# Input loaded ahead of the weights, and 64 keys in the second layer's first tile: a two-layer attention kernel on eight cores

## The chip, the cores and the metric

The kernel runs on the 8 cores of one Trainium2 chip. Every core does its own share and none waits for another. The time is that of the slowest core, in microseconds (us), as the device measures it. It is 140.41 us in the median of three runs (140.02 to 140.51).

## The reference, cut to what matters

The input is `x`, 4 sequences of 1024 tokens with 128 features. It is normalised, and then goes two ways: through one small attention (16 heads of 8, causal blocks of 32 tokens) and through a network of two layers, whose output gates the first.

```python
xn = _layernorm(x, axis=-1)
s = _L0_attn_ref(xn, L0_attn_Wqkv, L0_attn_Wout)
g = _silu(_L0_ffn_ref(xn, ...))        # two layers
x = x + s * g

def _layer(x, wqkv, qs, ksc, wo, lg, lb, w1, b1, w2, b2):
    h = shift_token(x)                 # half of the features from the token before
    q, k, v = split(h @ wqkv)          # 8 heads of 64
    q = l2norm(q) * qs; k = l2norm(k) * ksc
    q, k = rotary_xpos(q, k)
    o = local_attention(q, k, v)       # own window of 64 tokens and the one before
    x = x + o @ wo
    h = shift_token(x)
    h = layernorm(h) * lg + lb
    a, g = split(h @ w1 + b1)
    return x + (a * gelu(g)) @ w2 + b2
```

## The kernel before

Each core takes half a sequence and the tokens ahead of it that two layers of local attention reach back to: 640 tokens, with the features on the partitions. They are five tiles of 128 per layer, so the stream has ten tiles; tiles 0 to 4 are the first layer and 5 to 9 the second. The input comes in three chunks of 128, 256 and 256 tokens (`ICHUNKS`, line 51).

All work is written as small steps (`q_project:1`, `exps:7`), and each engine does its steps in the order of a list that is written out by hand: `PE_STEPS` (line 113), `ACT_STEPS` (136), `DVE_STEPS` (157) and `POOL_STEPS` (179). PE is TensorE, ACT ScalarE, DVE VectorE and POOL GpSimd. Steps wait for one another by semaphores, and an engine that waits holds up everything behind the step on its list. `B_...` (lines 84 to 110) gives each TensorE step its PSUM bank, and `take` (line 490) waits until the readers of what lay in the bank before are done. SyncE issues the loads in the order of lines 441 to 456: constants, chunk 0, the q and k weights, vectors, two halves of the position tables (`ltab`), chunks 1 and 2, the v weights, then all else. Steps with the name `warm` are matmuls whose result nobody reads.

The start of a chunk c: `n_centre:c` (517) subtracts the mean by a matmul with `centre_w`, `n_square`, `n_variance`, `n_logarithm` and `n_inverse` (791 to 805) give the scale, and `n_scale` (988) writes the normalised chunk to `X`. `n_shift` (807), on ScalarE, writes it to `R[0]`, with the upper 64 partitions moved by one token. `input_high` and `input_low` (1049, 1058), on VectorE, split `R[0]` into a rounded part and a rest; `wqkv_high` and `wqkv_low` (826, 1002) do so with the three parts of the weights. `project` (602) multiplies both by three matmuls of 512 columns. Tiles 0 and 5 need fewer queries (`NARROW`, line 48); there `q_project` (610) takes the unsplit values by matmuls at full precision.

After a projection of q or k, ScalarE squares it (850, 855) and VectorE sums the squares (1076, 1081) and multiplies it with the two tables of positions (1064, 1086). GpSimd adds the two products (1260, 1272) and scales them by the inverse norm (1265, 1277). TensorE turns the result (633, 640), ScalarE copies it to `qT` and `kT` (885, 893), and `scores` (647), the first matmuls of which read `lmask`, multiplies the two. `maxima`, `subtract`, `p_turn`, `exps`, `values`, `normalise`, `o_turn`, `o_copy`, `output` and `x_add` complete the attention of a tile. Steps beginning with `f_` are the second half of a layer by chunks, and those beginning with `a_` are the small attention: `a_project`, `a_multiply` (993) and `a_rotate` (1241) make its q and k, `a_expand` (1248) spreads k over heads, and `a_out_turn` and `a_out_project` (590, 596) are its last matmuls. `tables:0` to `tables:3` (1225) multiply the position tables by the scales of a layer, on GpSimd; 0 and 1 are the q and k tables of the first layer, 2 and 3 those of the second, which are made in place.

Of the kernel before, what the change touches and what calls it, by code (L numbers as in the profile page):

```python
# [101 lines left out]
B_S = (7, 0, 2, 0, 3, 5, 7, 6, 5, 1, 6, 4, 5, 1, 7, 1, 0, 2, 3, 1)
B_PT = (1, 5, 2, 0, 2, 4, 0, 2, 7, 2, 0, 7, 0, 1, 0, 5, 7, 2, 3, 5)
B_O = (1, 0, 3, 2, 3, 7, 0, 5, 6, 5)
B_OT = (1, 0, 7, 2, 4, 0, 4, 5, 3, 7)
B_Y = (2, 6, 1, 0, 4, 3, 4, 4, 1, 7)

B_FSTAT = (0, 2, 5, 4, 1, 7)
B_FUP = (7, 2, 1, 6, 3, 0, 7, 6, 3, 7, 1, 7, 3, 2, 6, 0, 7, 3)
B_FY = (0, 0, 3, 6, 6, 0)  # L110
# [3 lines left out]
    warm:0 warm:1 warm:2 warm:3 n_centre:0 warm:4 n_variance:0 warm:5 warm:6 warm:7 warm:8 warm:9 warm:10 warm:11  # L114
    warm:12 warm:13 warm:14 warm:15 warm:16 warm:17 warm:18 k_project:0 q_project:0 n_centre:1 n_centre:2
    n_variance:1 n_variance:2 a_project:0 a_project:1 a_project:2 a_values:0 a_project:3 a_project:4 a_project:5
    a_project:6 a_project:7 q_project:1 k_project:1 k_project:2 q_project:2 q_project:3 a_project:8 k_project:3
    q_turn:0 v_project:0 v_project:1 k_turn:0 a_project:9 a_project:10 q_turn:1 v_project:2 k_project:4 k_turn:1
    scores:0 a_project:11 v_project:3 a_values:1 q_project:4 p_turn:0 scores:1 p_turn:1 q_turn:2 q_turn:3 k_turn:2
    values:0 v_project:4 k_turn:3 scores:2 o_turn:0 scores:3 p_turn:2 k_turn:4 p_turn:3 output:0 values:1 q_turn:4  # L120
    p_turn:4 p_turn:5 o_turn:1 scores:4 a_scores:0 values:2 output:1 p_turn:6 p_turn:7 o_turn:2 f_centre:0
    a_turn:0 values:3 f_variance:0 a_output:0 output:2 o_turn:3 a_scores:1 f_ups:0 f_ups:1 f_ups:2 output:3
    a_scores:2 p_turn:8 a_out_turn:0 p_turn:9 f_down:0 f_centre:1 values:4 q_project:5 f_variance:1 k_project:5
    q_project:6 a_turn:1 k_project:6 o_turn:4 f_ups:3 f_ups:4 output:4 f_ups:5 q_turn:5 f_centre:2 a_values:2
    a_values:3 f_down:1 f_variance:2 k_turn:5 a_output:1 v_project:5 v_project:6 scores:5 q_project:7 k_turn:6
    k_project:7 q_turn:6 f_ups:6 f_ups:7 f_ups:8 a_out_turn:1 scores:6 p_turn:10 k_project:8 f_down:2 a_turn:2
    q_project:8 p_turn:11 a_out_project:0 v_project:7 p_turn:12 p_turn:13 values:5 k_project:9 v_project:8
    values:6 q_turn:7 k_turn:7 q_project:9 v_project:9 scores:7 o_turn:5 a_output:2 q_turn:8 k_turn:8 o_turn:6
    output:5 scores:8 output:6 a_values:4 q_turn:9 k_turn:9 p_turn:14 p_turn:15 p_turn:16 scores:9 f_centre:3
    values:7 p_turn:17 f_variance:3 p_turn:18 o_turn:7 values:8 p_turn:19 output:7 values:9 f_ups:9 o_turn:8  # L130
    f_ups:10 f_ups:11 a_scores:3 output:8 o_turn:9 f_down:3 f_centre:4 output:9 a_scores:4 f_variance:4 f_centre:5
    a_turn:3 a_out_project:1 f_variance:5 a_turn:4 a_output:3 a_out_turn:2 f_ups:12 a_output:4 f_ups:13 f_ups:14
# [4 lines left out]
    n_square:0 n_logarithm:0 n_inverse:0 n_shift:0 wqkv_high:0 wqkv_high:1 q_square:0 k_square:0 n_square:1  # L137
    n_square:2 wqkv_high:2 n_logarithm:1 n_inverse:1 n_logarithm:2 n_inverse:2 n_shift:1 n_shift:2 norm_floor:0
    norm_log:0 q_square:1 k_square:1 norm_inverse:0 masks:0 norm_floor:1 norm_log:1 q_square:2 q_copy:0 k_square:2
    norm_inverse:1 v_copy:0 v_copy:1 q_square:3 k_square:3 norm_floor:2 norm_log:2 q_copy:1 v_copy:2 k_copy:0  # L140
    k_copy:1 norm_inverse:2 wqkv_high:3 norm_floor:3 norm_log:3 wqkv_high:4 wqkv_high:5 norm_inverse:3 k_square:4
# [1231 lines left out]
```

## Time and profile before

| | before |
|---|---|
| median of 3 runs | 140.41 us (140.02 to 140.51) |
| profiled execution | 140.66 us |
| its span, slowest core (core 3) | 138.9 us |
| spans of the eight cores | 134.9 to 138.9 us |
| TensorE busy, matmuls | 126.8 us, 91% |
| VectorE busy | 110.8 us, 80% |
| ScalarE busy | 90.3 us, 65% |
| GpSimd busy | 59.2 us, 43% |

The span runs from the first to the last instruction of a core; 1.76 us of the execution lie outside it. Busy time counts instructions from start to end. Consecutive instructions of one engine overlap a little, and the ends of matmuls are modelled, so the steps from one start to the next say more than the durations. An engine that is idle costs time only when something that ends last waits for it.

### The profile page before, as it was taken

The page shows a single profiled execution, that of the slowest core. Times are in us where ns is not written, and L with a number is a line of the kernel's source. Part 1 is how long each engine was busy: PE and PEld are TensorE (multiplying, and loading weights), DVE is VectorE, ACT ScalarE, POOL GpSimd, SP SyncE. Part 2 cuts the span into 40 slices and gives each one's busy share as a digit, 9 for nine tenths or more (in the row PEclk, how much of TensorE's full clock was granted, in tenths as well). Part 3 has the DMA queues.
Part 4 walks back from the last instruction along what each step waited for, and adds up shares of the span by engine and source line. Part 5 has one row for each costly group of instructions (what it writes and reads, how often), then busy time and mean ns, then how long its engine had stood idle before and what let it go on. Part 6 is the DMA issues. An engine that isn't in the chain of part 4 may idle for free.

```text
span 138.9 us, 4574 instructions; the slowest of 8 cores (134.9 to 138.9 us)
## 1 busy us (share of the span) xinstructions
PE 126.8 (91%) x1690; PEld 103.5 (75%) x1690; DVE 110.8 (80%) x252; ACT 90.3 (65%) x206; POOL 59.2 (43%) x67
## 2 busy tenths in 40 slices
PE   5695699998999999999998989999999999989970
PEld 5593478766887989798686858778789888967760
DVE  1063996999999799699898989999999756674683
ACT  3161965999683535695499679868645487269950
POOL 2045455999989960022128363447990000000000
PEclk9999969999999999999999999999999999999998
DMA  3799994051021020000000040004300000000001
GB/s 42 256 269 315 296 287 185 2 117 38 5 58 26 20 62 0 5 0 5 2 0 5 0 111 11 0 0 107 92 5 0 5 0 5 0 5 0 7 24 57
DMA packets 5621, 8.41 MB, mean 61 GB/s; under 512 B 608, under 2 KB 3040, under 8 KB 5600
## 3 DMA queue, kind: packets, MB, share of 16 engines
q1 hardware_dynamic: 5600, 8.12, 21.0%
q8 instruction: 14, 0.23, 0.6%
q14 instruction: 7, 0.06, 0.1%
...
## 4 chain that ended last, share of the span: by engine, by line
PE 75%; DVE 8%; issue 5%; ACT 4%; POOL 3%; DMA 2%; SPq 0%; DVEq 0%; ACTq 0%; POOLq 0%
PE ps L497 59%; PE ps L506 16%; DMA x_in<-in_xT 2%; DVE lsplit L1061 1%; DVE R L1179 1%; POOL kr L1275 1%; ACT gel L947 1%; DVE nt L1084 1%; POOL qr L1263 1%; DVE kcos L1095 1%; DVE ksin L1093 1%; POOL kr L1280 1%; DVE hid L1170 1%; DVE A_OUT L1195 1%; DVE vexp L1032 1%
## 5 line engine op out<-in xcount | busy, mean ns | idle before, releaser
L497 PE MATMUL ps<-wqkv,lsplit 128*128 128x512 f32 x84 | 25.2, 425 | 2.5 <-issue 1.7
L497 PEld LDWEIGHTS ps<-wqkv,lsplit 128*128 128x128 f32 x84 | 14.7, 192 | 6.5 <-issue 2.9
L1263 POOL TENSOR_TENSOR qr<-qcos,qsin 128x512 f32<-128x512 f32 (+2 forms) x10 | 11.4, 1144 | 13.4 <-DVE qcos L1074 13.4
L908 ACT ACTIVATE pT<-ps 128x512 f32<-128x512 f32 (+2 forms) x20 | 10.2, 546 | 8.7 <-PE ps L506 6.4
L1275 POOL TENSOR_TENSOR kr<-kcos,ksin 128x512 f32<-128x512 f32 x10 | 13.2, 1320 | 5.9 <-DVE kcos L1095 5.9
L497 PE MATMUL ps<-fh,w 128*128 128x256 f32 (+7 forms) x72 | 13.3, 328 | 0.1
L786 ACT ACT_TABLE_LOAD x10 | 12.8, 1283 | 0.9 <-PEq L1365 0.7
L1102 DVE TENSOR_REDUCE smax<-ps 128x4 f32<-128x512 f32 (+2 forms) x20 | 11.8, 615 | 0.7 <-PE ps L497 0.7
L1112 DVE TENSOR_TENSOR prob<-ps,smax 128x512 f32<-128x512 f32 (+2 forms) x20 | 11.8, 618 | 0.3
L497 PEld LDWEIGHTS ps<-fh,w 128*128 128x128 f32 (+1 forms) x72 | 10.3, 178 | 1.4 <-issue 0.5
L1269 POOL TENSOR_TENSOR qr<-qr,rnorm 128x512 f32<-128x512 f32 (+2 forms) x10 | 9.6, 957 | 3.3 <-ACT rnorm L876 3.3
L497 PE MATMUL ps<-oT,wo 128*128 128x128 f32 (+2 forms) x80 | 11.0, 280 | 0.0
L1280 POOL TENSOR_TENSOR kr<-kr,rnorm 128x512 f32<-128x512 f32 x10 | 10.4, 1045 | 1.0 <-ACT rnorm L876 0.8
L853 ACT ACTIVATE sq<-ps 128x512 f32<-128x512 f32 (+2 forms) x10 | 5.4, 541 | 8.1 <-PE ps L497 8.1
L497 PEld LDWEIGHTS ps<-oT,wo 128*128 128x128 f32 x80 | 9.9, 191 | 0.8 <-issue 0.4
L506 PE MATMUL ps<-const,prob 128*128 128x128 f32 x70 | 10.5, 278 | 0.0
L497 PE MATMUL ps<-V,pT 128*64 128x65 f32 (+1 forms) x160 | 10.3, 225 | 0.0
L497 PE MATMUL ps<-kT,qT 64*64 64x128 f32 (+1 forms) x288 | 9.4, 269 | 0.0
L497 PEld LDWEIGHTS ps<-VB,pT 128*64 128x64 f32 x128 | 8.1, 137 | 1.7 <-issue 1.6
L1254 POOL TENSOR_TENSOR kexp<-kR,const 128x512 f32<-128x512 f32 (+1 forms) x5 | 4.5, 911 | 10.8 <-PE ps L497 10.8
L497 PEld LDWEIGHTS ps<-V,pT 128*64 128x64 f32 (+1 forms) x160 | 8.9, 134 | 0.3 <-issue 0.3
L497 PE MATMUL ps<-VB,pT 128*64 128x65 f32 x128 | 9.1, 224 | 0.0
...
## 6 DMA issues: line engine op xcount, KB each, us to landing
...
wqkv_in<-in_wqkv SPq DMA_DIRECT2D x6, 256.0 KB, 7.4
...
```

The costliest lines, as they stand in the source:

```text
L497: return nc.tensor.matmul(out_, l, r, start=start, stop=stop, skip_group_check=True)
L506: return nc.tensor.matmul(out_, in_, unit, is_transpose=True, start=True, stop=True, skip_group_check=True)
L786: act.add_instruction(mybir.InstLoadActFuncSet(name=nc.get_next_instruction_name(), engine=mybir.EngineType.Activation, act_func_set_id=wh ...
L853: nc.scalar.activation(sq[:, 0, 0:q_width(i)], ps[:, B_Q[i], 0:q_width(i)], ACT.Square).then_inc(l_qsq, 1)
L908: nc.scalar.activation(pT[:, grp, 0:q_chunks(i) * P], ps[:, B_PT[n], 0:q_chunks(i) * P], ACT.Exp).then_inc(l_exp[grp], 1)
L1102: v.tensor_reduce(smax[:, i % 2, PAIRS * grp:PAIRS * grp + nc_], ps[:, B_S[2 * i + grp], 0:nc_ * P].rearrange("p (s k) -> p s k", s=nc_), ...
L1112: v.tensor_tensor(prob[:, i % 2, grp, 0:nc_ * P].rearrange("p (s k) -> p s k", s=nc_), ps[:, B_S[2 * i + grp], 0:nc_ * P].rearrange("p (s ...
L1254: g.tensor_tensor(kexp[:, t % 2, 0:n * P].rearrange("p (b h k) -> p b h k", b=n, h=INGRP), tile(kR, t)[:, P - w:P].rearrange("p (b k) -> p ...
L1263: g.tensor_tensor(qr[:, i % 2, 0:q_width(i)], qcos[:, 0:q_width(i)], qsin[:, 0:q_width(i)], ALU.add).then_inc(l_qadd, 1)
L1269: g.tensor_tensor(q, q, rnorm[:, i % 2, q_norms(i)].unsqueeze(2).broadcast_to([P, q_heads(i), HD]), ALU.mult).then_inc(l_qn, 1)
L1275: g.tensor_tensor(kr[:, i % 2, :], kcos[:], ksin[:], ALU.add).then_inc(l_kadd, 1)
L1280: g.tensor_tensor(hd(kr[:, i % 2, :]), hd(kr[:, i % 2, :]), rnorm[:, i % 2, HEADS:2 * HEADS].unsqueeze(2).broadcast_to([P, HEADS, HD]), AL ...
```

## The change

- Chunk 0 of the input is loaded by ScalarE's queue, as that engine's first instruction. SyncE loads chunks 1 and 2 straight after the constants, ahead of the weights and tables.
- The split of chunk 0 (`input_high:0`, `input_low:0`) reads the normalised `X` itself and moves the upper 64 partitions by one token as it goes, in two operations each. It waits for `n_scale:0` and no longer for `n_shift:0`.
- Tile 5, the first of the second layer, has keys for its last 64 tokens alone. `k_project:5` becomes two matmuls at full precision on unsplit values, 64 rows by 256 columns each; `k_square`, `k_sum`, `k_multiply`, `k_add`, `k_scale` and `k_turn` work on 256 columns instead of 512, and `k_copy` puts the two halves in place. A row of the k table is added for it.
- The subtraction that makes `centre_w` becomes a step of its own, `centre:0`, behind `zeros:0`. `zeros` clears two more columns.
- All four lists and all banks are written anew. Three `warm` steps are added. `tables:2` stands third on GpSimd's list, before the steps that write ones.

```diff
@@ lists (heads of the new ones)
 PE_STEPS:
+    warm:0 warm:1 warm:2 warm:3 warm:4 n_centre:0 warm:5 n_variance:0 n_centre:1 n_centre:2 warm:6 n_variance:1
+    warm:7 n_variance:2 q_project:0 warm:8 warm:9 warm:10 k_project:0 warm:11 warm:12 warm:13 warm:14 warm:15
+    warm:16 warm:17 warm:18 q_project:1 k_project:1 q_project:2 a_project:0 a_project:1 a_project:2 a_values:0
+    warm:19 warm:20 warm:21 v_project:0 a_project:3 a_project:4 a_project:5 a_project:6 a_project:7 a_project:8
+    k_turn:0 k_project:2 v_project:1 v_project:2 q_turn:0 k_project:3 k_project:4 scores:0 v_project:3 q_project:3
...
-    f_ups:15 f_ups:16 f_ups:17 f_down:4 a_out_turn:3 a_out_project:2 f_down:5 a_out_turn:4 a_out_project:3
-    a_out_project:4
+    a_output:3 a_output:4 f_ups:12 f_ups:13 f_ups:14 f_ups:15 f_ups:16 f_ups:17 f_down:4 a_out_turn:3 a_out_turn:4
+    f_down:5 a_out_project:3 a_out_project:4
 ACT_STEPS:
+    n_square:0 n_logarithm:0 n_inverse:0 n_square:1 n_shift:0 n_square:2 wqkv_high:0 wqkv_high:1 n_logarithm:1
+    n_logarithm:2 n_inverse:1 n_inverse:2 q_square:0 n_shift:1 k_square:0 n_shift:2 norm_floor:0 norm_log:0
+    norm_inverse:0 wqkv_high:2 k_square:1 q_square:1 q_square:2 v_copy:0 norm_floor:1 norm_log:1 masks:0 k_copy:0
 DVE_STEPS:
+    constants:0 zeros:0 centre:0 n_scale:0 input_high:0 input_low:0 wqkv_low:0 wqkv_low:1 n_scale:1 n_scale:2
+    q_sum:0 input_high:1 input_low:1 q_multiply:0 input_high:2 k_sum:0 input_low:2 k_multiply:0 wqkv_low:2
+    a_spread:0 q_sum:1 a_multiply:0 a_multiply:1 a_multiply:2 k_sum:1 a_multiply:3 a_multiply:4 a_multiply:5
+    q_multiply:1 k_multiply:1 a_multiply:6 a_multiply:7 q_multiply:2 k_sum:2 a_multiply:8 k_multiply:2 maxima:0
 POOL_STEPS:
-    k_add:3 k_scale:3 q_add:4 k_add:4 k_scale:4 a_expand:0 a_expand:1 q_scale:4 tables:2 a_rotate:4 a_rotate:5
-    tables:3 a_expand:2 a_expand:3 a_expand:4 q_add:5 q_add:6 q_scale:5 k_add:5 k_scale:5 k_add:6 k_scale:6
+    tables:0 tables:1 tables:2 value_ones:0 sum_ones:0 q_add:0 k_add:0 a_rotate:0 k_scale:0 q_scale:0 a_rotate:1
+    a_rotate:2 q_add:1 k_add:1 q_scale:1 q_add:2 k_scale:1 k_add:2 q_scale:2 k_scale:2 k_add:3 q_add:3 q_scale:3
...
+    q_add:8 q_scale:7 k_add:8 q_scale:8 k_scale:8 a_expand:3 k_add:9 q_add:9 q_scale:9 a_expand:4 k_scale:9
@@ SyncE and ScalarE, loads
-            load_x(0)
+            for c in range(1, NCH):
+                load_x(c)
             load_wqkv(0)
             load_wqkv(1)
             sp.dma_start(vecs[:], a["vecs"]).then_inc(vecs_in, 16)
             load_ltab(0)
             load_ltab(1)
-            for c in range(1, NCH):
-                load_x(c)
...
+            nc.scalar.dma_start(cols(x_in, ICHUNKS[0]), cols(a["xT"], ICHUNKS[0])).then_inc(x_loaded[0], 16)
             load_set(EXP_AND_LN)
@@ keys of tile 5
+        def k_rows(i):
+            return P // 2 if i == TILES else P
...
             def k_project(i):
                 take(B_K[i], (l_ksq, i + 1), (l_kmul, i + 1))
-                project(i, 1, B_K[i], l_k)
+                if i == TILES:
+                    L, w = i // TILES, k_width(i)
+                    pe.wait_ge(wqkv_loaded[3 * L + 1], 16)
+                    pe.wait_ge(f_x, NCH * (L - 1) + 1)
+                    for r in range(P // k_rows(i)):
+                        last = mm(ps[64 * r:64 * r + 64, B_K[i], 0:w], R[2 * L][:, P - k_rows(i):P],
+                                  wqkv_in[:, INNER + w * r:INNER + w * r + w])
+                    last.then_inc(l_k, 1)
+                else:
+                    project(i, 1, B_K[i], l_k)
...
-                for c in range(PAIRS):
+                for c in range(k_width(i) // P):
                     last = turn(ps[:, B_KT[i], c * P:(c + 1) * P], kr[:, i % 2, c * P:(c + 1) * P])
@@ split of chunk 0
+            def moved(t):
+                return [(t[0:64, 0:P], X[0:64, 0:P]), (t[64:P, 1:P], X[64:P, 0:P - 1])]
             def input_high(n):
                 L, c = n // NCH, n % NCH
+                if n == 0:
+                    dve.wait_ge(zeros_made, 1)
+                    dve.wait_ge(n_x, 1)
+                    last = [v.tensor_copy(hi, x) for hi, x in moved(lsplit[0][:, 0])][-1]
+                    last.then_inc(l_hi, 1)
+                    return
```

## Rows read from the trace of the kernel before

**Rows 1.** Spans of the cores, us, and granted TensorE clock: cores 3, 6.

```profile
core 3: 138.9 us, clock 0.983
...
core 6: 134.9 us, clock 0.977
```

**Rows 2.** Timeline of TensorE, start of `scores:0` on core 3 and core 6.

```profile
32.35 0.30 PE L497 MATMUL ps<-lmask,ident_bf 64*64 64x256 bf16 x4 [0.37 <-ACT kT L900]
...
28.43 0.33 PE L497 MATMUL ps<-lmask,ident_bf 64*64 64x256 bf16 x4 [0.17 <-issue]
```

**Rows 3.** Chain of waits of core 3, its beginning: start, us, what.

```profile
0.74 0.37 SPq L441
...
1.17 3.37 DMA x_in<-in_xT
```

**Rows 4.** Timeline of core 3, 0 to 24 us: start, us, engine, line.

```profile
1.63 0.89 SPq L435 DMA_DIRECT2D wqkv_in<-in_wqkv  x2
...
4.67 0.77 PE L497 MATMUL ps<-x_in,centre_w 128*128 128x128 f32 x2 [1.45 <-DMA x_in<-in_xT]
...
7.76 0.63 ACT L810 ACTIVATE R<-X 64x128 f32<-64x128 f32 x2 [0.35 <-DVE X L991]
...
8.41 1.15 ACT L829 ACTIVATE wqkv<-wqkv_in 128x512 fp32r<-128x512 f32 x2
...
10.34 0.89 POOL L1236 TENSOR_TENSOR lrot<-ltab,vecs 128x320 f32<-128x320 f32 x1 [0.46 <-DMA ltab<-in_ltab]
...
11.88 0.94 PE L497 MATMUL ps<-wqkv,lsplit 128*128 128x512 f32 x3 [1.50 <-issue]
...
15.64 0.47 ACT L800 ACTIVATE sq<-ps,floor 128x256 f32<-128x256 f32 x1 [0.23 <-PE ps L497]
...
17.80 1.71 ACT L810 ACTIVATE R<-X 64x256 f32<-64x256 f32 x4 [0.43 <-DVE X L991]
...
20.93 3.40 PE L497 MATMUL ps<-wqkv,lsplit 128*128 128x512 f32 x12
```

**Rows 5.** Windows of core 3: busy time of the engines, PEclk, DMA share, GB/s.

```profile
18.00:20.00 2.00, 2.00 (x6) 1.54 (x6) 1.99 (x10) 1.89 (x6) 0.88 (x3) 0.53 0.99 294
...
66.00:82.00 16.00, 14.73 (x210) 11.42 (x205) 14.54 (x33) 12.21 (x29) 7.67 (x8) 1.00 0.03 8
```

**Rows 6.** Timeline of core 3, VectorE, 17 to 36 us.

```profile
18.36 0.38 DVE L1000 TENSOR_TENSOR rot<-ps,arot 128x32 f32<-128x32 f32 x3
...
22.93 0.69 DVE L1079 TENSOR_REDUCE nt<-sq 128x8 f32<-128x512 f32 x1 [0.92 <-ACT sq L853]
...
23.53 0.68 DVE L1072 TENSOR_TENSOR qsin<-ps,lrot 128x512 f32<-128x512 f32 x1
```

**Rows 7.** Timeline of core 3, GpSimd, 22 to 106 us.

```profile
25.40 1.30 POOL L1263 TENSOR_TENSOR qr<-qcos,qsin 128x512 f32<-128x512 f32 x1
...
50.87 1.04 POOL L1254 TENSOR_TENSOR kexp<-kR,const 128x512 f32<-128x512 f32 x1 [0.96 <-PE ps L497]
```

**Rows 8.** Timeline of core 6, TensorE, 3 to 8 us: `n_centre:0`.

```profile
3.54 0.77 PE L497 MATMUL ps<-x_in,centre_w 128*128 128x128 f32 x2 [0.31 <-DMA x_in<-in_xT]
```

**Rows 9.** DMA issues of core 3, 2.1 to 2.6 us: KB, us to landing.

```profile
wqkv_in<-in_wqkv SPq DMA_DIRECT2D x1, 256.0 KB, 4.8
```

**Rows 10.** Timeline of core 3, 62 to 84 us: a subtraction alone, beside GpSimd.

```profile
66.56 0.43 DVE L1061 TENSOR_TENSOR lsplit<-R,lsplit 128x256 fp32r<-128x256 f32 x1
...
80.01 1.04 POOL L1280 TENSOR_TENSOR kr<-kr,rnorm 128x512 f32<-128x512 f32 x1 [0.77 <-ACT rnorm L876]
...
80.03 1.30 DVE L1061 TENSOR_TENSOR lsplit<-R,lsplit 128x256 fp32r<-128x256 f32 x1
```

**Rows 11.** Groups of VectorE by line and shape: busy us, mean ns, idle before.

```profile
L1084 DVE TENSOR_REDUCE nt<-sq 128x8 f32<-128x512 f32 x10 | 6.8, 676 | 0.0
...
L1079 DVE TENSOR_REDUCE nt<-sq 128x4 f32<-128x256 f32 x1 | 0.4, 411 | 0.0
```

**Rows 12.** Timeline of core 3, 118 to 139 us: the last gate product.

```profile
135.20 0.29 DVE L1190 TENSOR_TENSOR A_OUT<-A_OUT,R 128x128 f32<-128x128 f32 x1 [0.15 <-ACT A_OUT L847]
```

More of the change, by code:

```diff
@@ L102 @@
[L102 to L110, printed above, removed]
-PE_STEPS = """
[L114 to L132, printed above, removed]
-    f_ups:15 f_ups:16 f_ups:17 f_down:4 a_out_turn:3 a_out_project:2 f_down:5 a_out_turn:4 a_out_project:3
-    a_out_project:4
@@ new lines @@
+B_WARM = (0, 0, 0, 0, 0, 1, 0, 3, 5, 5, 5, 2, 2, 2, 2, 2, 2, 2, 2, 3, 3, 3)
+B_CENTRE = (0, 2, 1)
+B_VAR = (1, 0, 3)
+B_APROJ = (0, 5, 6, 7, 0, 6, 5, 0, 6, 0, 2, 1)
+B_ASCORE = (1, 0, 1, 0, 2)
+B_AV = (7, 4, 1, 5, 0)
+B_APT = (6, 2, 6, 2, 6)
+B_AO = (5, 7, 1, 2, 6)
+B_AOT = (7, 0, 3, 6, 0)
+B_AS = (6, 4, 5, 6, 0)
+B_Q = (4, 1, 2, 4, 1, 2, 3, 1, 3, 7)
+B_K = (3, 4, 7, 5, 0, 2, 0, 4, 0, 5)
+B_V = (3, 1, 4, 3, 7, 6, 3, 2, 4, 6)
+B_QT = (0, 5, 3, 2, 5, 1, 6, 4, 2, 4)
+B_KT = (3, 7, 6, 2, 1, 2, 1, 1, 3, 3)
@@ L135 @@
 """
 ACT_STEPS = """
[L137 to L141, printed above, removed]
@@ L156 @@
+    f_gate:9 f_gate:10 f_gate:11 o_copy:9 f_square:4 a_exps:3 f_logarithm:4 f_square:5 f_inverse:4 a_exps:4
+    f_move:4 f_logarithm:5 f_inverse:5 f_move:5 f_gate:12 f_gate:13 f_gate:14 f_gate:15 f_gate:16 gate_tanh:0
+    f_gate:17 a_out_turned:3 a_out_turned:4 a_kept:3 a_kept:4 gate_tanh:1 gate_tanh:2
 """
 DVE_STEPS = """
-    constants:0 zeros:0 n_scale:0 input_high:0 input_low:0 wqkv_low:0 wqkv_low:1 q_multiply:0 k_sum:0 k_multiply:0
-    wqkv_low:2 q_sum:0 n_scale:1 a_spread:0 n_scale:2 a_multiply:0 a_multiply:1 a_multiply:2 input_high:1
@@ L178 @@
+    normalise:9 f_hidden:9 a_maxima:4 a_subtract:4 f_hidden:10 x_add:9 f_hidden:11 f_scale:4 f_scale:5
+    a_normalise:3 f_add:3 a_normalise:4 f_hidden:12 f_hidden:13 f_hidden:14 gate_product:0 f_hidden:15 gate:0
+    f_hidden:16 f_hidden:17 f_add:4 f_add:5 gate_product:1 gate_product:2 gate:1 gate:2
 """
 POOL_STEPS = """
-    value_ones:0 sum_ones:0 tables:0 tables:1 q_add:0 k_add:0 a_rotate:0 a_rotate:1 a_rotate:2 a_rotate:3
-    q_scale:0 k_scale:0 q_add:1 k_add:1 q_scale:1 q_add:2 k_scale:1 k_add:2 q_add:3 q_scale:2 k_scale:2 q_scale:3
@@ L186 @@
+    k_add:4 k_scale:3 k_scale:4 q_add:4 a_rotate:3 q_scale:4 a_rotate:4 a_expand:0 a_expand:1 tables:3 a_expand:2
+    a_rotate:5 q_add:5 q_add:6 k_add:5 q_scale:5 k_add:6 k_scale:5 k_scale:6 q_scale:6 k_add:7 q_add:7 k_scale:7
+    q_add:8 q_scale:7 k_add:8 q_scale:8 k_scale:8 a_expand:3 k_add:9 q_add:9 q_scale:9 a_expand:4 k_scale:9
 """
@@ L421, in table_width @@
         def table_width(L, which):
-            return (TILES + (L == 1 and which == 0)) * HD
+            return (TILES + (L == 1)) * HD
         def values_ready(i):
@@ L985, in zeros @@
                 v.memset(R[0][64:P, 0:1], 0.0)
+                for part in range(2):
+                    v.memset(lsplit[0][64:P, part, 0:1].bitcast(F32), 0.0)
                 v.memset(R[1][64:P, WIN:WIN + 1], 0.0).then_inc(zeros_made, 1)
@@ L1060, in input_low @@
                 dve.wait_ge(l_hi, n + 1)
+                if n == 0:
+                    last = [v.tensor_tensor(lo, x, hi.bitcast(F32), ALU.subtract) for (lo, x), (hi, _) in zip(
+                        moved(lsplit[0][:, 1]), moved(lsplit[0][:, 0]))][-1]
+                    last.then_inc(l_split, 1)
+                    return
                 v.tensor_tensor(cols(lsplit[L][:, 1], split_chunk(n)), cols(R[2 * L], split_chunk(n)), cols(lsplit[L][:, 0], split_chunk(n)).bitcast(F32),
@@ L1197, in gate @@
                 v.tensor_tensor(cols(x_in, FCHUNKS[-1][c]), cols(x_in, FCHUNKS[-1][c]), cols(A_OUT, FCHUNKS[-1][c]), ALU.add).then_inc(g_out, 1)
-            steps = dict(constants=constants, zeros=zeros, n_scale=n_scale,
+            steps = dict(constants=constants, centre=centre, zeros=zeros, n_scale=n_scale,
                          a_multiply=a_multiply, wqkv_low=wqkv_low,
```

132 lines of the change are left out of this document (72 added, 60 removed).

## The prediction

> **What bounds the kernel now.** I began with the spans of the eight cores, because the time is that of the slowest, and beside them the start of the first score matmul (`scores:0`) on each. The reader is to see two columns that move together. Core 6 starts `scores:0` at 28.43 us and ends at 134.9; core 3 starts it at 32.35 and ends at 138.9 [rows 1, 2]. Over the eight cores the difference of the two runs only from 105.8 to 106.6 us. So a microsecond that is won ahead of `scores:0`, with the same work left, is a microsecond at the end. The second half transmits; it does not absorb.
>
> So I read the start of core 3. The chain of waits begins with the load of chunk 0, 3.37 us long [rows 3]. In the timeline the first statistics matmul starts at 4.67, the shift of the normalised chunk at 7.76, the rounding of the weights at 8.41, and the first projection at 11.88. The next projection starts at 20.93: chunks 1 and 2 are loaded behind weights and tables, their logarithm is at 15.64 and their shift at 17.80 [rows 4]. Between 18 and 20 us TensorE is at the lower of its two clock levels (granted clock 0.53, nearly all of it at 1.2 GHz), after sparse work, and it moves only 6 matmuls there [rows 5].
>
> From then on VectorE is the pace: its 512-column operations follow each other every 0.60 us from 22.93 on, each 0.68 long with overlap, and its last wait for long is the 0.92 us ahead of 22.93 [rows 6]. GpSimd starts `q_add:1` at 25.40 and goes on without a pause [rows 7]. I therefore count the gain on VectorE, at equal work done.
>
> **The change, part by part.** Times are those of the profiled run, 138.9 us of span and 140.66 in all, 0.25 above the median of the three runs; I take the gain off the median.
>
> Chunk 0 from ScalarE's queue. SyncE issues the constants at 0.74 and chunk 0 after that, at 1.17 [rows 3]. If only the issue slot of 0.43 is saved, `n_centre:0` starts at 4.24 instead of 4.67. The nearest row on the other side is core 6, where the same load lets it start at 3.54 [rows 8]. I take 3.9, between the two, 0.8 earlier. ScalarE's own issue costs nothing, as that engine has nothing to do before the square that follows `n_centre:0`. The Trainium skill, "DMA: Bandwidth & Descriptors", section "Issuing engines are not separate DMA queues", speaks against more: DMAs of several engines run on the same DMA engines and only the issue time is saved. By that rule the start is 4.24 and my forecast 137.3.
>
> Chunk 0 split from X. The chain from `n_centre:0` to X is unchanged, 3.09 us (4.67 to 7.76), so X stands at 7.0. The split no longer waits for the shift on ScalarE (0.63), which leaves the chain. It becomes four half-height operations instead of two; they run while ScalarE rounds the weights. ScalarE now does the shift (0.63), one square of chunk 2 (about 0.35, under the 0.47 of a logarithm of that width) and both roundings (1.15): done at 9.1 [rows 4]. The k weights land in time: they took 4.8 us from the second issue of the pair that begins at 1.63 [rows 4, 9], and 256 KB put ahead of them cost 0.9 us at the 294 GB/s of [rows 5], so 7.8. `wqkv_low:1` then ends between 9.8 and 10.4, and `k_project:0` starts at about 10.1, where it was 11.88.
>
> Chunks 1 and 2 ahead of the weights. They are there long before ScalarE gets to them. After 9.1 it needs four steps of at most 0.47 (two logarithms, two inverses, 1.75), the square of q (0.35) and one shift of 0.85 (half of 1.71) [rows 4]: the shift of chunk 1 ends at 12.05, that of chunk 2 at 13.4. The split of chunk 1 is a copy of about 0.3 and a subtraction of 0.43 if nothing disturbs it [rows 10], so `q_project:1` could start at 12.8.
>
> Then the price. The tables land later (10.34 becomes about 11.4 for the second [rows 4]), and GpSimd now does `tables:2` at once, two more operations of about 0.89. So its table work fills 9.4 to about 15, just where VectorE splits chunks 1 and 2. What that may cost is in [rows 10], where the same subtraction is 0.43 us alone, and 1.30 when GpSimd starts an operation 0.02 earlier. Five operations are exposed (two splits of two, and `wqkv_low:2`): between 0 and about 0.7 each, 0 to 3.2 in all. The Trainium skill, "SBUF — State Buffer", section "Who interferes with whom", says that a VectorE instruction with two SBUF inputs waits for the whole of a GpSimd instruction that reads SBUF. The 1.30 agrees; by that rule each of the five waits, the lead is 0.4 and the time 139.2.
>
> From the split of chunk 1 to the point before `q_multiply:1`, VectorE has six operations of 512 columns at 0.60, six of 256 at about 0.37, and five narrow ones, 1.0 together (three take 0.38) [rows 6, 11]: 6.8. That ends at 12.8 + 6.8 + 0.2 for small waits, 19.8, if nothing contends; at 23.0 with the whole price, which is also later than anything else in the way. I take 20.8, near the lower end, as the operations that read PSUM lie between the exposed ones. Before, `q_multiply:1` began at 23.53 [rows 6]. After has one sum more done (0.60) and two multiplications less (0.75), so the lead is 23.53 - 20.8 - 0.15 = 2.6 us, with ends 0.4 and 3.6. GpSimd does not hold it back: from a landing at 11.4 it has four table operations at 0.89 and then ten others (the ones, the sums and scales of tile 0, three rotations), which I estimate at half of a wide sum's 1.30 each, together 10 us. So `q_add:1` starts near 21.4 against 25.40 [rows 7].
>
> 64 keys in the second layer's first tile. The sum of squares and the two multiplications on VectorE fall from 676 to 411 ns each [rows 11], three of them 0.8 us in all; GpSimd and ScalarE save as well, TensorE two transposes. In 66 to 82 us TensorE is at 14.73 of 16 us and VectorE at 14.54 [rows 5], so only part of it can be on the path: 0 to 0.8, I take 0.5. `k_project:5` itself stays four short matmuls against three long ones, no difference. It no longer needs rounded weights or the split; what it does need, `f_x`, is what `q_project:5` beside it needs already.
>
> The tail. `a_out_project:2` and `a_out_turn:4` move ahead of `f_down:5`. The last gate product waited 0.15 us for ScalarE's copy of the last projection [rows 12], and the turn's evacuation no longer lies between. 0 to 0.4, I take 0.3.
>
> Orders anew are costed at nothing beyond these: the same steps, and the difference of the two columns in [rows 1, 2] says that what follows `scores:0` runs at a fixed length. Cover for the later weights of the second layer is ample. If the new order of the second half were worse, its price is the third rival.
>
> Sum: 2.6 + 0.5 + 0.3 = 3.4; 140.41 - 3.4 = 137.0 us.
>
> **The rivals.** First, nothing contends: lead 3.6, the other terms at their ends (0.8, 0.4): 140.41 - 4.8 = 135.6. For it: the delay of [rows 10] needs a GpSimd operation that has just begun. Against it: three tables back to back.
>
> Second, the start comes only in part. Either every exposed split waits, or TensorE again falls to its lower level after the sparse stretch that now lies near 15 to 20 us, and VectorE waits for it as it did (0.92) [rows 6]. That leaves a lead of 0.4 or of 1.7, and with the other two terms 139.2 or 137.9: about 138.5.
>
> Third, the later half gives the lead back. `a_expand:3` and `a_expand:4` now stand ahead of `k_scale:9` on GpSimd, 1.04 us each [rows 7]; if TensorE then stands at `k_turn:9`, up to 2.1 of 3.4 is lost: 139.1. Against it: TensorE now does four turns and one `values` before it.
>
> Fourth, slower. `tables:2` and the ones stand ahead of `q_add:0` on GpSimd, and `q_add:1` follows 10 us behind the landing of the second table. `tables:2` is then done (1.8 saved) and one rotation is still to do (0.7), so GpSimd is level with before when `q_add:1` starts at 26.5. With 0.8 won elsewhere the whole is slower by 0.7 us when it starts at 28.0, that is with a landing at 18.0 instead of 11.4; at 18.3 the time is 141.4. Against it: the table moved behind 256 KB only.
>
> Fifth, the change does not do what it says: chunks 1 and 2 share the DMA engines with all else and land hardly earlier. Then only the keys and the tail are left, 0.6 or so: 139.8.
>
> **How the numbers follow.** Forecast 0.45 (own range 136.0 to 138.0), first rival 0.18, second 0.14, third 0.08, fifth 0.08, fourth 0.07. The range reaches from under the first rival, 135.0, to above the third, 139.5; the fourth and fifth are left out. A difference of about 0.5% (0.7 us) is what a measurement of this kernel can tell from none. Faster by more than that: 0.45 + 0.18 + 0.14 + 0.08 = 0.85; within it 0.08; slower 0.07.
>
> **What would show it.** Right: `n_centre:0` at 3.5 to 4.3, `k_project:0` near 10, `q_project:1` at 12.8 to 14.5, `q_multiply:1` at 20 to 22 on the slowest core, and span less `scores:0` longer than 106 by about the moved work, 2.4 us. Splits near 1.3 us against 0.4 would show the second rival, a granted clock of half between 15 and 24 too. Wrong: VectorE standing still for the tables after 14 us, TensorE idle at `k_turn:9`, or a longer stretch between 66 and 82.

## The result, and the profile after

The changed kernel takes 135.57 us in the median of four runs (134.90 to 136.28), against 140.22 (139.75 to 140.51) for the kernel before on the same chip: a ratio of 0.967, 95% interval 0.961 to 0.973. That is 4.65 us less; 3.4 were forecast. The profiled execution took 136.28 us, with a span of 134.5. Medians, ratios and means below leave out the executions in which the cores of one die ran at a lower granted clock, or which took over 1.5% longer than the fastest of the same kernel.

The spans first, as before. Core 6, the fastest then [rows 1], is the slowest now; core 3, the slowest then, gains 6.3 us:

```profile
core 3: 132.6 us, clock 0.993
core 4: 134.1 us, clock 0.994
...
core 6: 134.5 us, clock 0.993
```

The timeline of core 6 after, by the rows that answer to [rows 2, 4, 6, 7]: start, us, engine, line, operation, and in brackets the idle time before it with what ended it.

```profile
0.73 0.40 ACTq L984 DMA_DIRECT2D x_in<-in_xT  x1
...
3.85 0.80 PE L508 MATMUL ps<-x_in,centre_w 128*128 128x128 f32 x2 [0.20 <-DVE centre_w L1008]
...
9.33 1.27 ACT L849 ACTIVATE wqkv<-wqkv_in 128x512 fp32r<-128x512 f32 x2 [1.30 <-DMA wqkv_in<-in_wqkv]
...
11.43 0.94 PE L508 MATMUL ps<-wqkv,lsplit 128*128 128x512 f32 x3
...
13.07 0.64 DVE L1095 CAST lsplit<-R 128x256 fp32r<-128x256 f32 x1 [0.32 <-ACT R L830]
13.74 0.86 DVE L1105 TENSOR_TENSOR lsplit<-R,lsplit 128x256 fp32r<-128x256 f32 x1
...
14.74 2.31 PE L508 MATMUL ps<-wqkv,lsplit 128*128 128x512 f32 x9 [0.49 <-DVE lsplit L1105]
...
21.04 0.68 DVE L1116 TENSOR_TENSOR qsin<-ps,lrot 128x512 f32<-128x512 f32 x1
...
22.40 1.30 POOL L1308 TENSOR_TENSOR qr<-qcos,qsin 128x512 f32<-128x512 f32 x1
...
26.74 0.30 PE L508 MATMUL ps<-lmask,ident_bf 64*64 64x256 bf16 x4 [0.53 <-DVE rot L1029]
```

ScalarE stands 1.30 us for the weights here, and `k_project:0` starts at 11.43. On core 4 it starts at 11.27 with no such wait. On the other six cores it starts at 9.35 to 9.73, and `q_multiply:1` (21.04 here) at 18.8 to 19.5. What cores 4 and 6 have in common is TensorE's pace in the statistics. Core 4, `n_centre:0` and the two matmuls of `n_variance:1`:

```profile
4.02 0.80 PE L508 MATMUL ps<-x_in,centre_w 128*128 128x128 f32 x2 [0.38 <-DVE centre_w L1008]
...
8.01 1.06 PE L508 MATMUL ps<-sq,mean_w 128*128 128x256 f32 x2
```

and the same pair on core 0:

```profile
6.81 0.60 PE L508 MATMUL ps<-sq,mean_w 128*128 128x256 f32 x2
```

1.06 us against 0.60, and the same 1.06 on core 6. The window's granted clock reads 1.00 on all three. TensorE had paused on both slow cores ahead of `n_centre:0`, 0.38 and 0.20 us, for `centre_w` and so for the constants; on core 0 it ran through from its first matmul. The new list has the statistics of all three chunks ahead of `k_project:0`, so their slower pace delays it.

The windows of core 6 after, as in [rows 5]:

```profile
14.00:16.00 2.00, 1.51 (x9) 1.13 (x8) 2.00 (x6) 0.44 (x2) 2.00 (x3) 1.00 1.00 295
...
18.00:20.00 2.00, 2.00 (x13) 1.82 (x13) 1.92 (x7) 1.19 (x4) 1.90 (x3) 1.00 1.02 332
...
66.00:82.00 16.00, 15.68 (x147) 11.68 (x145) 14.40 (x33) 13.96 (x31) 7.02 (x9) 1.00 0.04 10
```

TensorE keeps its upper level (granted clock 1.00 in place of 0.53), and VectorE, which had stood nearly still at 12 to 14 us on core 3 before (0.03 of 2.00 busy), is full from 14 on.

Where the gain lies is read at points where both kernels have done much the same: `q_multiply:1`, and the writes of `f_add` to `R`. VectorE on core 3 before, then on core 6 after, at `f_add:0`, `f_add:1` and `f_add:2`:

```profile
65.03 0.85 DVE L1179 SCALAR_TENSOR_TENSOR R<-ps,vecs,R 64x192 f32<-64x192 f32 x2 [0.22 <-PE ps L497]
...
77.80 0.98 DVE L1179 SCALAR_TENSOR_TENSOR R<-ps,vecs,R 64x256 f32<-64x256 f32 x2
...
88.81 0.71 DVE L1179 SCALAR_TENSOR_TENSOR R<-ps,vecs,R 64x128 f32<-64x128 f32 x2
```

```profile
62.27 0.84 DVE L1224 SCALAR_TENSOR_TENSOR R<-ps,vecs,R 64x192 f32<-64x192 f32 x2
...
73.68 0.98 DVE L1224 SCALAR_TENSOR_TENSOR R<-ps,vecs,R 64x256 f32<-64x256 f32 x2 [0.51 <-PE ps L508]
...
84.77 0.72 DVE L1224 SCALAR_TENSOR_TENSOR R<-ps,vecs,R 64x128 f32<-64x128 f32 x2
```

Between the two slowest cores the 4.4 us of span divide so: 23.53 - 21.04 = 2.49 up to `q_multiply:1`; 41.50 - 41.23 = 0.27 from there to `f_add:0`; 12.77 - 11.41 = 1.36 to `f_add:1`; and 61.10 - 60.82 = 0.28 to the end. From `q_multiply:1` on, 1.91 of the 4.4 are won. Not all of that is the change. From `f_add:1` to `f_add:2` core 3 took 11.01 before, and core 1 took 11.02, where the other six took 10.33 to 10.34. So 0.68 of the 1.91 is time that core 3 had lost there and six cores had not; why these two lost it stays open.

### The profile page after: what moved, and what is told of

It is laid out like the page before. It is cut to its first block, busy times and chain, and to the rows that moved or that the text cites. A ratio compares the mean times of both kernels' runs of the same rounds, so it can differ in the third digit from the quotient of the medians.

```text
span 134.5 us, 4587 instructions; the slowest of 8 cores (132.3 to 134.5 us)
## 1 busy us (share of the span) xinstructions
PE 126.9 (94%) x1695; PEld 102.0 (76%) x1695; DVE 109.8 (82%) x256; ACT 89.2 (66%) x206; POOL 57.9 (43%) x67
## 4 chain that ended last, share of the span: by engine, by line
PE 79%; DVE 8%; issue 4%; ACT 4%; DMA 2%; DVEq 0%; ACTq 0%
PE ps L508 61%; PE ps L517 17%; DMA const<-in_const 2%; ACT L806 1%; DVE kcos L1140 1%; DVE rot L1029 1%; DVE lsplit L1105 1%; DVE hid L1215 1%; DVE R L1224 1%; ACT sq L820 1%; ACT R L830 1%; DVE ksin L1138 1%; DVE lsplit L1095 1%; DVE vexp L1061 1%; DVE nt L1128 1%
## 5 line engine op out<-in xcount | busy, mean ns | idle before, releaser
L508 PE MATMUL ps<-wqkv,lsplit 128*128 128x512 f32 x81 | 23.4, 416 | 0.5 <-DVE lsplit L1105 0.5
L1308 POOL TENSOR_TENSOR qr<-qcos,qsin 128x512 f32<-128x512 f32 (+2 forms) x10 | 11.4, 1143 | 17.6 <-DVE qcos L1118 17.5
L508 PEld LDWEIGHTS ps<-wqkv,lsplit 128*128 128x128 f32 x81 | 13.6, 188 | 4.5 <-issue 1.5
L1320 POOL TENSOR_TENSOR kr<-kcos,ksin 128x512 f32<-128x512 f32 (+1 forms) x10 | 12.7, 1270 | 3.7 <-DVE kcos L1140 3.7
L508 PEld LDWEIGHTS ps<-fh,w 128*128 128x128 f32 (+1 forms) x72 | 10.4, 178 | 2.8 <-issue 2.1
L1326 POOL TENSOR_TENSOR kr<-kr,rnorm 128x512 f32<-128x512 f32 (+1 forms) x10 | 9.9, 1002 | 2.3 <-ACT rnorm L896 2.3
L937 ACT ACTIVATE oT<-ps 128x512 f32<-128x512 f32 (+2 forms) x10 | 5.5, 547 | 6.4 <-PE ps L517 6.4
L508 PE MATMUL ps<-mean_w 128*128 128x128 f32 x44 | 8.3, 337 | 1.1 <-DVE mean_w L1003 1.1
L508 PEld LDWEIGHTS ps<-mean_w 128*128 128x128 f32 x44 | 7.4, 241 | 2.3 <-DVE mean_w L1003 1.1
```

The lines of the kernel that those rows point to most:

```text
L508: return nc.tensor.matmul(out_, l, r, start=start, stop=stop, skip_group_check=True)
L937: nc.scalar.activation(oT[:, 0:q_width(i)], ps[:, B_OT[i], 0:q_width(i)], ACT.Copy).then_inc(l_oT, 1)
L1308: g.tensor_tensor(qr[:, i % 2, 0:q_width(i)], qcos[:, 0:q_width(i)], qsin[:, 0:q_width(i)], ALU.add).then_inc(l_qadd, 1)
L1320: g.tensor_tensor(kr[:, i % 2, 0:k_width(i)], kcos[:, 0:k_width(i)], ksin[:, 0:k_width(i)], ALU.add).then_inc(l_kadd, 1)
L1326: g.tensor_tensor(k, k, rnorm[:, i % 2, k_norms(i)].unsqueeze(2).broadcast_to([P, k_heads(i), HD]), ALU.mult).then_inc(l_kn, 1)
```

## Experiments

The theory after the result: chunk 0, the load order and the new lists give the start; something in the stretch from `f_add:0` to `f_add:1` gives another 1.4. Open were which part does which, and whether the clock counts. Beside the medians I use the mean of the spans of all cores, since the slowest of eight hangs on which core comes late by chance: 132.89 us for the changed kernel (72 spans, its mean granted clock 0.99 or more on each). A further run of the unchanged after kernel gave 135.59 us.

### The start, one part alone: only chunk 0's queue

The kernel before, with one load moved.

```diff
-            load_x(0)
+            nc.scalar.dma_start(cols(x_in, ICHUNKS[0]), cols(a["xT"], ICHUNKS[0])).then_inc(x_loaded[0], 16)
             load_set(EXP_AND_LN)
```

> The kernel before, with chunk 0 loaded by ScalarE's queue instead of SyncE's; order of all else unchanged. Theory (the second queue is worth about 0.8 us of start, and a microsecond won there comes out at the end where nothing else is late): n_centre:0 at 3.4 to 4.0 on all cores, the cores that keep their clock end 0.7 to 0.9 earlier, time 139.0 to 139.5. Rival (before, chunks 1 and 2 are what is awaited, so an earlier chunk 0 alone brings nothing): n_centre:0 earlier, q_multiply:1 where it was, time 139.8 to 140.3.

138.42 us against 139.97, ratio 0.990 (0.987 to 0.992): 1.55 us, about twice what the theory gave it, and its rival is out. The timeline of core 6 of this kernel:

```profile
0.74 0.41 ACTq L959 DMA_DIRECT2D x_in<-in_xT  x1
...
3.13 0.79 PE L496 MATMUL ps<-x_in,centre_w 128*128 128x128 f32 x2
...
10.62 1.46 PE L496 MATMUL ps<-x_in,centre_w 128*128 128x256 f32 x4
...
19.03 0.68 DVE L1072 TENSOR_TENSOR qsin<-ps,lrot 128x512 f32<-128x512 f32 x1
```

`q_multiply:1` starts at 19.03, and at 19.0 to 20.2 on all cores but one. That is where the changed kernel's good cores stand (18.8 to 19.5), with chunks 1 and 2 still behind the tables. The reason is in rows of before that the prediction did not read: `n_centre:1`, on core 3 and then on core 6.

```profile
13.34 1.13 PE L497 MATMUL ps<-x_in,centre_w 128*128 128x256 f32 x4
...
11.26 1.11 PE L497 MATMUL ps<-x_in,centre_w 128*128 128x256 f32 x4 [0.40 <-DMA x_in<-in_xT]
```

On core 3, and on six others, it waits for no DMA: it stands behind `k_project:0` on TensorE's list. So the second and third chunks were late because the first projection was. Only on core 6, whose chunk 0 came early anyway [rows 8], is the load of chunk 1 the next thing late.

One load brings twice its own lead for a second reason. In the mean of the eight profiled cores `n_centre:0` comes 1.0 us earlier than before (3.41 against 4.42), but `k_project:0` 1.7 earlier (9.40 against 11.07). Between the two lie VectorE's split of chunk 0 and its share of the weights (`wqkv_low:0`, `wqkv_low:1`). GpSimd's first table operation and these two operations on the weights, on core 3 before and then on core 6 of this kernel:

```profile
8.41 0.75 POOL L1236 TENSOR_TENSOR lrot<-ltab,vecs 128x320 f32<-128x320 f32 x1 [4.98 <-DMA ltab<-in_ltab]
...
9.95 1.84 DVE L1005 TENSOR_TENSOR wqkv<-wqkv_in,wqkv 128x512 fp32r<-128x512 f32 x2
```

```profile
7.57 1.29 DVE L1005 TENSOR_TENSOR wqkv<-wqkv_in,wqkv 128x512 fp32r<-128x512 f32 x2
...
8.98 0.75 POOL L1236 TENSOR_TENSOR lrot<-ltab,vecs 128x320 f32<-128x320 f32 x1 [5.50 <-DMA ltab<-in_ltab]
```

The split and the weights together take 1.87 to 1.88 us on all eight cores here and on core 6 before, and 2.44 to 3.33 on the other seven before, where GpSimd starts on its tables before VectorE starts the second of these two. So the price that the prediction feared for chunks 1 and 2 was being paid for chunk 0, and the earlier load ended it. This is read from the rows; moving the tables alone in the kernel before was not tried.

The one core of eight that kept none of this is core 5, in the windows of this kernel:

```profile
12.00:14.00 2.00, 1.60 (x7) 0.87 (x5) 1.88 (x5) 1.77 (x5) 0.73 (x1) 1.00 0.98 324
14.00:16.00 2.00, 1.31 (x17) 1.15 (x16) 1.95 (x6) 1.51 (x5) 1.26 (x1) 0.93 0.95 320
16.00:18.00 2.00, 2.00 (x6) 1.70 (x7) 1.99 (x10) 1.92 (x5) 1.03 (x3) 0.50 0.94 274
```

TensorE, 1.60 and 1.31 of 2 us busy from 12 to 16, drops to the lower level; `q_multiply:1` is at 21.59, and the span is 136.3, where the other seven end at 133.7 to 134.9. How busy the engine was does not settle it alone: core 3 was busy for the same 1.60 and 1.31 us there and kept its clock.

```profile
14.00:16.00 2.00, 1.31 (x17) 1.00 (x15) 2.00 (x5) 1.61 (x4) 1.12 (x1) 1.00 0.93 283
```

### The start, undone: chunk 0 back on SyncE's queue, and all three on ScalarE's

The changed kernel, with `load_x(0)` second on SyncE's list again.

> The changed kernel with chunk 0 on SyncE's queue again, second there, behind the constants and ahead of chunks 1 and 2. Theory: in the changed kernel n_centre:0 waits last for centre_w, that is for the constants, so a part of the issue slot of 0.43 us is covered: 0.1 to 0.4 us slower, 135.7 to 136.0. Rival: the second queue also brings the chunk in faster, and all the rest shifts by a microsecond: 136.4 or more.

136.57 us, ratio 0.976 (0.972 to 0.980): 1.0 slower than the changed kernel on the same chip, and 133.71 in the mean of the cores, 0.82 more. The forecast of 0.1 to 0.4 missed. Core 0 waits for the chunk again:

```profile
4.66 0.77 PE L508 MATMUL ps<-x_in,centre_w 128*128 128x128 f32 x2 [1.01 <-DMA x_in<-in_xT]
```

After that pause the pair of `n_variance:1` takes 1.06 on this core too, and 0.81 to 1.06 on seven of the eight; `k_project:0` starts there at 10.97 to 11.82. In the mean of the eight cores `n_centre:0` comes 0.56 later than in the changed kernel, and `k_project:0` 1.1 later: the delay is not made good on the way, it grows.

Next, all three chunks on ScalarE's queue, beside the weights on SyncE's.

> The changed kernel with all three chunks on ScalarE's queue, so that SyncE issues the weights straight after the constants, 0.9 us earlier. Theory: on the slowest cores ScalarE waited for the weights (1.30 us on core 6), and this is won there: 134.7 to 135.3. Rival: the loads share the DMA engines, and what the weights gain the chunks lose: 135.4 to 136.0.

137.86 us, ratio 0.985 (0.981 to 0.988), 2.3 slower than the changed kernel; neither the theory nor its rival allowed for that. The DMA issues of chunks 1 and 2 (KB each, median us to landing) on core 6, first here, then in the changed kernel:

```profile
x_in<-in_xT ACTq DMA_DIRECT2D x2, 128.0 KB, 5.6
```

```profile
x_in<-in_xT SPq DMA_DIRECT2D x2, 128.0 KB, 3.2
```

On its own queue a chunk shares the DMA engines with the weights that were issued at the same time; on SyncE's, ahead of them, it does not. The second queue pays for the small load that comes first and costs time for the others.

### The load order under the new lists: chunks 1 and 2 back behind the tables

```diff
-            for c in range(1, NCH):
-                load_x(c)
             load_wqkv(0)
...
             load_ltab(1)
+            for c in range(1, NCH):
+                load_x(c)
```

> The changed kernel with chunks 1 and 2 loaded behind the tables again, where they stood before; chunk 0 stays on ScalarE's queue. Theory: the early chunks are what starts everything earlier; with these orders ScalarE meets the square of chunk 1 ahead of the weights' rounding and waits for a landing near 11, so the first projection moves from 9.4 to 13 or later and the time goes up by 4 us or more, to 139.5 or more. Rival: the place of two small loads matters little, since all loads share the DMA engines: under 136.3.

141.35 us in the median of three (140.98 to 141.60), ratio 1.013 (1.005 to 1.021), 5.8 slower than the changed kernel. The new list has `n_centre:1` ahead of `k_project:0`, and TensorE stands for it, on core 0:

```profile
11.19 2.04 PE L508 MATMUL ps<-x_in,centre_w 128*128 128x256 f32 x4 [6.18 <-DMA x_in<-in_xT]
```

So the early chunks are a condition of the new lists. They are no gain by themselves, as the next run says.

### The new code under the old lists

All of the change except its lists and banks (`centre:0` added to the old list).

> All of the changed code (loads, split of chunk 0, 64 keys) under the four lists and banks of the kernel before. Theory: the loads are worth little without the order, because TensorE still has the statistics of chunks 1 and 2 behind the first two projections; what stays is chunk 0 (about 0.6), the keys (0.5 to 1.3): 138.4 to 139.4. Rival: the order is only a consequence and the code alone gives nearly all: 136.5 or less.

One execution counts, 138.85 us with spans of 134.5 to 137.0, so there is no interval. The four cores that kept their clock end at 134.5 to 134.8, no earlier than with chunk 0's queue alone (133.7 to 134.9; cores with full clock 134.26 in the mean of six runs). Hence early chunks 1 and 2, the split from X and short keys, together, show no gain under the old lists. At `f_add:0` and `f_add:1`, core 7:

```profile
63.63 0.85 DVE L1225 SCALAR_TENSOR_TENSOR R<-ps,vecs,R 64x192 f32<-64x192 f32 x2 [0.22 <-PE ps L509]
...
76.38 0.98 DVE L1225 SCALAR_TENSOR_TENSOR R<-ps,vecs,R 64x256 f32<-64x256 f32 x2
```

12.75 us, as before (12.77).

### Full keys in tile 5, all else as changed

```diff
         def k_rows(i):
-            return P // 2 if i == TILES else P
+            return P
```

> The changed kernel with all 128 rows of keys in tile 5 again (project, 512 columns, four turns), all else as changed. Theory: between f_add:0 and f_add:1 the changed kernel won 1.36 us (12.77 before, 11.41 after), and that is the narrowed keys; the time goes up by 1.0 to 1.4 us, to 136.6 to 137.0, and f_add:0 to f_add:1 is 12.4 or more. Rival: the new order won it, and the keys are worth no more than the 0.5 us of the prediction: 135.7 to 136.1.

136.02 us, ratio 0.974 (0.967 to 0.982). The medians differ from the changed kernel's by 0.45, less than the theory's 1.0 to 1.4, but the slowest core sets those, and no core of this profile has a pair of 1.06 us. The mean of the cores is 133.81, 0.92 more; from `q_multiply:1` to the end it is 114.4 to 114.6 on the profiled cores, against 113.3 to 113.5. Core 6:

```profile
60.08 0.84 DVE L1224 SCALAR_TENSOR_TENSOR R<-ps,vecs,R 64x192 f32<-64x192 f32 x2
...
72.34 0.98 DVE L1224 SCALAR_TENSOR_TENSOR R<-ps,vecs,R 64x256 f32<-64x256 f32 x2 [0.43 <-PE ps L508]
```

12.26 us. The stretch is thus 12.77 before, 12.75 with short keys alone, 12.26 with new lists alone, and 11.41 with both. This stretch alone misleads, as the lists also move work across its ends: the next one, to `f_add:2`, takes 10.32 to 10.42 under the old lists with full keys and 10.57 to 10.60 with short ones, but 11.31 to 11.46 and 11.09 to 11.24 under the new lists. So I take all that lies between `f_add:0` and the end of the span, in us, on the eight cores of four profiles: chunk 0's queue alone and the new code under the old lists, full keys and the changed kernel under the new.

| keys in tile 5 | old lists | new lists |
|---|---|---|
| full | 73.10 to 73.27 | 73.21 to 73.43 |
| short | 73.34 to 73.44 | 72.18 to 72.39 |

The new lists alone gain nothing there, the short keys alone cost 0.2, and both together gain 0.9. The short keys are worth 1.0 where the lists put the freed time to use, and nothing where they do not. Ahead of that, from `q_multiply:1` to `f_add:0`, the new lists win 0.3 with either keys (41.13 to 41.40 against 41.47 to 41.57).

### The clock

The warm matmuls 8 to 21 taken out of the changed kernel, which leaves gaps on TensorE at 10 to 17 us.

> The changed kernel without warm:8 to warm:21, 14 matmuls that nobody reads, which stand in TensorE's gaps between q_project:0 and v_project:0. Theory: they keep TensorE at its upper level; without them most cores show a granted clock of half somewhere between 12 and 24 us, as cores 0, 2 and 3 did before, and the slowest core loses 0.9 to 1.6 us: 136.5 to 137.2. Rival: TensorE is not the pace there and nothing changes: 135.3 to 135.9.

137.69 us in the median of three (136.10 to 138.09), ratio 0.985 (0.978 to 0.992): 2.1 slower than the changed kernel, more than the theory's 0.9 to 1.6. The core spans of all ten executions, sorted by their own mean clock: 7 kept 0.99 or more and took 133.1 us; 45 between 0.97 and 0.99 took 133.95; 28 below took 136.2. The windows of core 7:

```profile
12.00:14.00 2.00, 0.63 (x2) 0.57 (x3) 1.97 (x5) 0.89 (x3) 2.00 (x4) 0.66 0.97 327
14.00:16.00 2.00, 2.00 (x6) 1.58 (x5) 2.00 (x5) 1.15 (x4) 2.00 (x6) 0.50 0.93 311
```

Then the reverse: 13 more warm matmuls for the kernel before.

```diff
-    ... warm:18 k_project:0 q_project:0 n_centre:1 n_centre:2
-    n_variance:1 n_variance:2 a_project:0 ...
+    ... warm:18 warm:19 warm:20 warm:21 warm:22 k_project:0 q_project:0 n_centre:1 n_centre:2
+    warm:23 warm:24 warm:25 n_variance:1 n_variance:2 warm:26 ... warm:31 a_project:0 ...
```

> The kernel before, with 13 more warm matmuls of 128 columns in bank 6 put into the sparse stretch before q_project:1; nothing else. Theory (the fall of the granted clock at 12 to 24 us, which some cores of the kernel before show and no core of the changed kernel, is 1 to 1.5 us of the 4.65): granted clock 1.00 at 12 to 24 us on all cores, no core at 137 us of span or more, slowest core 136 to 137, time 138.4 to 139.0. Rival (the lower clock costs nothing, the cores wait for the loads anyway): the clock is 1.00 and the time stays at 139.8 to 140.3.

139.45 us, ratio 0.997 (0.995 to 0.999): faster by 0.5, less than the theory's 1.0 to 1.6. All 96 spans keep their clock, but their mean is 136.79, where before's cores with full clock took 135.85: the added matmuls cost something themselves. Between `k_project:0` and `q_multiply:1` that is 0.3: the stretch takes 10.35 to 10.37 us on all eight cores here. Four of the added matmuls stand ahead of `k_project:0`; what they cost was not measured apart.

The same stretch gives the size of the fall. In the profiles of the kernel before and of the one with chunk 0's queue moved, twelve of sixteen cores take 10.06 to 10.10 and keep their clock ahead of `q_multiply:1`; the other four lose it and take 11.56 to 11.65. The fall costs a core 1.5 us there. By the spans it is more: in the 39 runs of the kernel before that stand beside the experiments, 81 core spans with a mean clock under 0.99 average 137.86, the other 231 average 135.85, a difference of 2.0, into which goes all else that differs between such cores. In 36 of the 39 at least one core was hit (median 139.95 us); the three others took 138.3 to 138.7, about 1.3 less.

### Three parts that make no difference

Chunk 0 split from `R[0]` behind `n_shift:0` again:

> The changed kernel with chunk 0 split from R[0], behind n_shift:0, as before, in one copy and one subtraction. Theory: the split is off the path, since VectorE then waits for the rounding of the weights on ScalarE anyway: within 0.2 us, 135.4 to 135.8. Rival: the 0.63 us of the shift come back in full: 136.1 to 136.3.

135.24 us, ratio 0.968 (0.963 to 0.972), mean of the cores 132.86.

`tables:2` moved back behind `a_expand:1` on GpSimd's list, to free the splits of chunks 1 and 2 from its company:

> The changed kernel with tables:2 moved back behind a_expand:1 on GpSimd's list. Theory (GpSimd's table work at 9.8 to 16 us lengthens the splits of chunks 1 and 2 on VectorE): the subtractions of the split of 0.8 to 1.0 us come down to 0.43, q_multiply:1 0.3 to 0.9 earlier, mean span of the cores 132.0 to 132.6 instead of 132.9, time 134.7 to 135.3. Rival (other GpSimd work moves up beside the splits, or VectorE waits for something else there): mean span 132.8 or more, time 135.4 or more.

135.34 us, ratio 0.967 (0.964 to 0.971), mean of the cores 132.87. The copy and the subtraction of chunk 1 on core 0 are no shorter, as they stand beside `tables:0` and `tables:1` (10.03 to 13.1), not beside `tables:2`:

```profile
10.86 0.78 DVE L1095 CAST lsplit<-R 128x256 fp32r<-128x256 f32 x1 [0.32 <-ACT R L830]
11.67 0.85 DVE L1105 TENSOR_TENSOR lsplit<-R,lsplit 128x256 fp32r<-128x256 f32 x1
```

Last, an attempt on core 6's wait for weights: steps of chunk 1 fill it.

```diff
-    n_square:2 wqkv_high:0 wqkv_high:1 n_logarithm:1 n_logarithm:2 n_inverse:1 n_inverse:2
+    n_square:2 n_logarithm:1 n_inverse:1 wqkv_high:0 wqkv_high:1 n_logarithm:2 n_inverse:2
```

> The changed kernel with n_logarithm:1 and n_inverse:1 ahead of both weight roundings on ScalarE's list, and n_scale:1 ahead of wqkv_low:0 on VectorE's. Theory (the slowest cores are those whose q and k weights land late, and ScalarE stands idle for them 1.3 us): 0.4 to 0.7 us less on those cores, 0 to 0.3 more on the others, spread of the spans smaller, time 135.0 to 135.4. Rival (k_project:0 is what the path follows, and it starts 0.6 later on the other cores): mean span 133.3 or more, time 135.6 to 136.2.

135.61 us, ratio 0.971 (0.966 to 0.976), mean of the cores 133.15. The spread in the profiled run is small (132.3 to 133.2), but other runs take up to 136.9 us, and the mean rises by 0.26. No version was found that beats the changed kernel by more than runs differ.

## Why the prediction was right, and where it was wrong

The time lies inside the range, 1.4 us under the forecast. It coincides with the first rival's 135.6, yet not by that rival's way: it wanted nothing to contend, and the split of chunk 1 did take 0.64 + 0.86 us on core 6.

**The lead at `q_multiply:1`: size right, cause wrong.** 2.6 was forecast, 2.49 - 0.15 = 2.34 measured; that the sizes agree is in part luck. But the step "chunks 1 and 2 are loaded behind weights and tables", read as what made the second projection late, does not hold. Chunk 0's queue alone brings the good cores to the same point. The 0.8 for it was near the lead of the load itself (1.0 in the mean of the cores), but on the cores with full clock its worth is 135.85 - 134.26 = 1.6, as the split of chunk 0 and the weights then run ahead of GpSimd's tables. The row that showed it was already there: core 6 before, the one core with `n_centre:0` at 3.54 [rows 8], had `q_multiply:1` at 19.41 and a span of 134.9 [rows 1]. It was used as a bound for one matmul, not as the experiment that it was.

**Why chunk 0 comes that much earlier.** The Trainium skill, "DMA: Bandwidth & Descriptors", section "Issuing engines are not separate DMA queues", would save the issue alone, 0.43 here, and the time would be 137.3. The measurement decides against that: from its issue the load took 3.2 us in the median of the eight cores before, and 2.3 in the run with that edit alone, beside the 0.43. That loads of several engines share the same DMA engines, as it says, agrees with the run that had all chunks on ScalarE's queue, 5.6 us against 3.2. Chunk 0 ahead of the constants on SyncE's queue, which would tell the second queue from the first place in a queue, was not tried.

**"`k_project:0` starts at about 10.1".** On six cores 9.35 to 9.73; on the two slowest 11.27 and 11.43. The weights, which the step rested on, were late on core 6 alone (1.30 us), and there TensorE is free at about the same time as they are. In the profiles of the changed kernel, of its further run and of the edits to the split and to `tables:2`, 32 cores in all, six have the pair at 1.06, and their `k_project:0` is at 11.1 to 11.4; the other 26 have it at 0.60 to 0.63 and start at 9.2 to 10.5. Five of the six paused for the constants, 0.16 to 0.38 us. That the pause makes the pace is argued from these rows, and not all rows bear it out: with full keys two cores paused 0.29 and 0.33 us and had the pair at 0.64 and 0.60, and `k_project:0` at 10.4. A kernel with one more `warm` step ahead of `n_centre:0`, which would tell, was not tried.

**What follows `q_multiply:1`: the term that was mis-sized.** Keys 0.5 and tail 0.3 were forecast, 0.8. From `q_multiply:1` to the end the eight cores with chunk 0's queue alone took 114.58 to 114.76, those of the changed kernel 113.31 to 113.54: 1.25 less in the mean, 1.4 at equal work. (The 1.91 between the two slowest cores holds 0.68 that only cores 1 and 3 had lost.) The mis-sized term is the keys: 0.9 to 1.0, above their upper end of 0.8, and nothing under the old lists. "Orders anew are costed at nothing" was close for the lists alone, 0.3 ahead of `f_add:0` and nothing behind it; the step that failed is to cost the keys and the order apart, as the keys pay through the order only. That the time behind `scores:0` was nearly constant over the cores [rows 1, 2] showed only that one list always takes about the same time; it said nothing of another list. The sign shows it too: span less `scores:0` was to be 2.4 longer than 106, and is 107.7 to 107.9. The tail's 0.3 has a match, as from `f_add:2` to the end the old lists take 49.98 to 50.22 and the new ones 49.65 to 49.83; which step does it was not tried, and the new lists spend as much or more between `f_add:1` and `f_add:2`.

**The clock.** It does not fall, as the forecast assumed, thanks to the warm matmuls. Its fall had been counted at about 0.9 for the second rival; it costs a core 1.5 up to `q_multiply:1`.

**The split from X** is worth nothing on the time. The reason was right for the chain (the shift leaves it), but ScalarE's roundings are what `k_project:0` waits for.

Together, from 139.97 to 135.57: chunk 0's queue 1.55; of the 2.85 that are left, 1.37 is what a core with full clock gains by lists and keys (134.26 to 132.89). About 1.5 is what the slowest core gains beyond that. I put it down to the granted clock, which no core loses any more, while up to two in eight now run their statistics slowly; this last share is an estimate from the means.
